# Rows of every fourth expert turned by VectorE in 32x32 squares, and one more shared unit inside the expert loop

## The diff under test

VectorE turns the rows of experts 3, 7, ..., 63. It has a transpose of 32x32 squares within 32 partitions; sixteen instructions, each of 32 partitions by four squares, read from one group of 32 partitions and write to another, so together they turn 128x512. TensorE's transposes and ScalarE's copy are left out for these experts, and the counts of the semaphore between them are of the others alone. VectorE turns expert e' in its loop after hidden and the units of e'-2. LATE is 13, so fourteen units follow the first three of the loop in place of thirteen; by the formula of first_unit they fall on experts 6, 10, 14, 18, 22, 26, 29, 33, 37, 41, 45, 49, 53, 56 in place of 7, 11, 15, 19, 23, 27, 32, 36, 40, 44, 48, 52, 56.

```diff
-LATE = 14
+LATE = 13
+BLK = 32
...
+        def by_blocks(e):
+            return e % 4 == 3
+        def by_tensor(e):
+            return sum(not by_blocks(d) for d in range(e))
...
             def transposes(e):
                 pe.wait_ge(g_in[e % GX], 16 * (e // GX + 1))
                 if e:
-                    pe.wait_ge(gxT_ready, e)
+                    pe.wait_ge(gxT_ready, by_tensor(e))
...
             def gate_up(e):
                 pe.wait_ge(gu_in[e % U], 16 * (e // U + 1))
-                pe.wait_ge(gxT_ready, e + 1)
+                if by_blocks(e):
+                    pe.wait_ge(blocks_ready, e // 4 + 1)
+                else:
+                    pe.wait_ge(gxT_ready, by_tensor(e + 1))
...
-                if e + 1 < E:
+                if e + 1 < E and not by_blocks(e + 1):
                     transposes(e + 1)
                 gate_up(e)
...
-                if e + 1 < E:
+                if e + 1 < E and not by_blocks(e + 1):
                     gx_copy(e + 1)
...
+            def turn_blocks(e):
+                dve.wait_ge(g_in[e % GX], 16 * (e // GX + 1))
+                dve.wait_ge(gu_done, e - 1)
+                for i in range(P // BLK):
+                    for j in range(P // BLK):
+                        last = nc.vector.transpose(
+                            gxT[j * BLK:(j + 1) * BLK, e % 2, :, i * BLK:(i + 1) * BLK],
+                            gx[i * BLK:(i + 1) * BLK, e % GX, 0:D].rearrange("q (c j a) -> q j c a", c=KC, a=BLK)[:, j, :, :])
+                last.then_inc(blocks_ready, 1)
...
                 if e == 1:
                     statistics()
+                if e + 2 < E and by_blocks(e + 2):
+                    turn_blocks(e + 2)
...
-            for t in range(2 * TB, 3 * TB):
+            for t in range(2 * TB + 1, 3 * TB):
                 shared_down(t)
```

More of the change, by code:

```diff
@@ L242, in main_block @@
         g_in = [sem(f"eg_in{u}") for u in range(GX)]
+        blocks_ready = sem("blocks_ready")
         gT_done, gxT_ready, gu_done, eg_ready, hid_ready, dn_done, y_ready = (
@@ L739, in bank_free @@
                     pe.wait_ge(hid_ready, E)
-                    pe.wait_ge(gxT_ready, E)
+                    pe.wait_ge(gxT_ready, by_tensor(E))
                     pe.wait_ge(y_ready, E)
@@ L1104, in gx_copy @@
             def gx_copy(e):
-                act.wait_ge(gT_done, e + 1)
+                act.wait_ge(gT_done, by_tensor(e + 1))
                 if e >= 2:
```

## The computation

```python
gx = xp[buf_tok]                                       # 64 experts x 128 rows x 512
gu = jnp.einsum('ech,ehi->eci', gx, gate_up_proj)      # contracts over the 512 columns
g, u = jnp.split(gu, 2, axis=-1)
hid = jax.nn.silu(g) * u
eo = jnp.einsum('eci,eih->ech', hid, down_proj) * buf_w[..., None]
routed = jnp.zeros((T + 1, h), x.dtype).at[buf_tok.reshape(-1)].add(eo.reshape(-1, h))[:T]
shared = jax.nn.silu(xf @ shared_gate_w.T) * (xf @ shared_up_w.T) @ shared_down_w.T
return (routed + shared).reshape(b, s, h)
```

## Baseline

| what | value |
|---|---|
| median of three runs | 539.35 us (539.1 to 539.52) |
| the profiled execution, its span | 538.66 us, 537.3 us |
| busy: TensorE, VectorE, ScalarE, GpSimd | 521.9, 257.4, 167.5, 226.9 us |
| the stretch 200 to 480 us: TensorE busy | 100%, at full granted clock |
| the transposes' line in the chain of waits | 5% of the span, 64 experts |
| transfers under way, 200 to 470 us | 320 to 344 GB/s, busy share 1.02 to 1.04 |

### One profiled run, no edit

How to read it: one execution, slowest core, us unless ns; L and a number is a source line. 1 busy time by engine, 2 the same in 40 slices (tenths; PEclk the granted TensorE clock), 3 DMA queues, 4 the chain that set the end, 5 groups by cost and what they waited for, 6 DMA issues and landing times.

```text
span 537.3 us, 8210 instructions
## 1 busy us (share of the span) xinstructions
PE 521.9 (97%) x3015; PEld 355.5 (66%) x3015; DVE 257.4 (48%) x681; ACT 167.5 (31%) x344; POOL 226.9 (42%) x221
## 2 busy tenths in 40 slices
PE   6999999889999999999999999999999999999997
PEld 3445544445466878778778787877877877885433
DVE  1887679999922323323233133233233332334583
ACT  4776597776211122121111221221211211210000
POOL 4062153764152154454355453553553653544100
PEclk9999999999999999999999999999999999999999
DMA  9957286869546599999999999999999999987994
GB/s 295 381 187 264 78 274 227 321 196 400 208 135 238 173 299 345 345 329 344 346 281 343 335 313 350 305 330 345 300 345 342 342 338 342 327 166 99 360 414 190
DMA packets 54000, 155.19 MB, mean 289 GB/s; under 512 B 7296, under 2 KB 8832, under 8 KB 52416
## 3 DMA queue, kind: packets, MB, share of 16 engines
q1 hardware_dynamic: 34192, 109.47, 54.6%
q0 software_dynamic: 16320, 40.39, 31.1%
q10 hardware_dynamic: 3440, 4.72, 2.5%
HBM read 116.28 MB, written 38.28 MB: 288 GB/s over the span
## 4 chain that ended last, share of the span: by engine, by line
PE 66%; DVE 13%; DMA 13%; issue 4%; SPq 2%; ACT 2%; POOL 0%; DVEq 0%; POOLq 0%; ACTq 0%
PE bank L887 28%; PE bank L901 9%; DMA out<-y,table 8%; PE bank L756 6%; PE bank L774 6%; PE bank L876 5%; PE bank L908 5%; PE bank L657 4%; DMA raw_down<-in_sh_down 3%; DVE x L1177 2%; DMA gu_w<-out 2%; DVE bn L1180 2%; DVE ones_hi L1242 2%; PE bank L645 1%; SPq L343 1%
## 5 line engine op out<-in xcount | busy, mean ns | idle before, releaser
L887 PE MATMUL bank<-gxT,gu_w 128*128 128x128 f32 x1536 | 182.1, 276 | 0.0
L887 PEld LDWEIGHTS bank<-gxT,gu_w 128*128 128x128 f32 x1536 | 176.6, 192 | 0.3 <-issue 0.3
L1401 DVE TENSOR_TENSOR hidT<-bank,eg 64x128 f32<-64x128 f32 x192 | 55.8, 290 | 185.5 <-ACT eg L1118 183.8
L580 POOL DMA_INDIRECT out<-y,table x33 | 52.1, 1580 | 115.8 <-DVE y L1410 75.7
L756 PE MATMUL bank<-xnT,upT 128*128 128x512 f32 x192 | 88.0, 598 | 1.2 <-ACT sg L1019 0.7
L1108 ACT ACTIVATE gxT<-bank 128x512 f32<-128x512 f32 x64 | 38.2, 597 | 127.0 <-PE bank L876 127.0
L586 POOL DMA_INDIRECT gx<-rows_dram,table x64 | 63.0, 984 | 27.3 <-issue 15.2
L580 POOL DMA_INDIRECT odd_sum<-y,table x31 | 49.0, 1581 | 46.5 <-DMA odd_sum<-y,table 42.2
L1118 ACT ACTIVATE eg<-bank 128x256 f32<-128x256 f32 x64 | 24.5, 383 | 135.6 <-PE bank L887 135.6
L901 PE MATMUL bank<-dn_w,hidT 128*128 128x512 f32 x128 | 65.6, 594 | 0.5 <-DVE hidT L1401 0.5
L756 PEld LDWEIGHTS bank<-xnT,upT 128*128 128x128 f32 x192 | 34.4, 191 | 36.9 <-issue 34.1
(11 more groups left out here) (174 smaller groups left out, 435.1 us busy)
## 6 DMA issues: line engine op xcount, KB each, us to landing
gu_w<-in_gate_up SPq DMA_DIRECT2D x64, 768.0 KB, 10.3
dn_w<-in_down SPq DMA_DIRECT2D x32, 768.0 KB, 11.3
x<-in_x SPq DMA_DIRECT2D x4, 1024.0 KB, 13.8
feat_dram<-feat SPq DMA_DIRECT2D x16, 256.0 KB, 3.6
out<-shid SPq DMA_DIRECT2D x8, 512.0 KB, 4.0
odd_sum<-shid SPq DMA_DIRECT2D x8, 512.0 KB, 4.6
rows_dram<-rows ACTq DMA_DIRECT2D x4, 1024.0 KB, 9.6
gu_w<-out SPq DMA_DIRECT2D x4, 1024.0 KB, 9.7
```

What stands on the lines that cost most here:

```text
L580: pool.indirect_dma_start(sums[lane(e)], bass.IndirectOffsetOnAxis(ap=table[:, e:e + 1], axis=0), y[:, e % YB, :], None, compute_op=ALU.ad ...
L887: last = nc.tensor.matmul(GU[e % 2][:, m * P:(m + 1) * P], gu_w[:, e % U, c, m * P:(m + 1) * P], gxT[:, e % 2, c, :], start=(c == 0), stop ...
L1401: last = nc.vector.tensor_tensor(hidT[h[1], q % 3, h[0], :], GU[v][u[1], u[0] * P:(u[0] + 1) * P], eg[g[1], g[0] * P:(g[0] + 1) * P], ALU. ...
```

## On the chip

New time over old: 1.0104, so slower.

The kernel became slower: 545.0 us median of three runs (544.26 to 545.53) against 539.35, a ratio of 1.0104 with a 95% interval of 1.0081 to 1.0127. The profiled execution has a span of 544.1 us, 6.8 more than the 537.3 before.

A forecast was written before the change was run, and what follows sets the result against it. The prediction took TensorE to bound the loop: 6.6 us of transposes removed, 2.58 us added for a unit, -4.0 us; some 2.8 us of waits left -1.2 us, so 538.2 us, between 535.2 and 543.0.

The forecast's parts named there:

- TensorE bounds the loop: Expert loop: TensorE's pieces follow without a gap until 456.70 us, so shortening its work there moves the end as much.
- a group of transposes is worth 0.44 us: Expert loop, TensorE: removing one group saves 0.44 us; fifteen of sixteen turned experts lie before the handover, 6.6 us.
- One more unit in the loop costs 2.58 us: Expert loop, TensorE: the down unit moved in from the tail adds 2.58 us.
- Sixteen instructions at an estimated 0.27 us: VectorE's turn of one expert: 4.3 us in all, squares ready at about 5.8 us after gate_up of e'-2 ends.
- its own sum: Whole kernel: -4.0 us without new waits, plus some 2.8 us of waits, so -1.2 us and 538.2 us.
- The seven waits: TensorE before gate_up, experts 31 to 59: squares 0.3 us late six times, 1.0 us at expert 59, some 2.8 us.
- What follows the loop gives nothing back: Tail behind the loop: it loses the moved down unit but waits there on transfers, so nothing was credited.
- The way to the other side: VectorE's turn instructions at 0.30 us or more: waits outweigh the 4.0 us; about 547 us at 0.35; slower given 0.29.

The follow-up runs named there:

- the kernel with the short turn: Changed kernel with a turn of four instructions of 128 partitions instead of sixteen of 32, squares staying in their own group; 536.7 us, ratio 0.9955.

## Review

### Why the prediction was wrong

The main cause: TensorE waits for VectorE. VectorE needs 5.04 us for the rows of one expert (a turn: sixteen instructions, each on four squares of 32x32), and from expert 31 on it mostly has less than that before TensorE comes for them. For expert 47 it began at 404.32 us; TensorE was free at 408.51 and had to wait until 409.46. These waits and the slower restart behind each cost 10.4 us in the expert loop. Taking out sixteen groups of TensorE's transposes gave 7.0 back and the unit (a piece of the shared part on TensorE) moved into the loop cost 2.6. That makes 6.0; the loop became 5.7 us longer. When only the fourteen units in the loop were moved, so that each stood just ahead of a turned expert's gate_up, the kernel took 534.69 us in place of 545.0, with the same turns.

Point by point:

- *TensorE bounds the loop, and a group of transposes is worth 0.44 us.* Right. With a turn cut to 0.88 us, which leaves the squares in wrong places, the loop was 4.4 us shorter than before, and 16 x 0.44 less the unit's 2.58 is 4.46.
- *One more unit in the loop costs 2.58 us.* Right: with that alone the loop was 2.6 us longer (336.15 against 333.56).
- *Sixteen instructions at an estimated 0.27 us turn the rows of an expert in 4.3 us.* This is the step that failed. Each takes 0.302 us, they start 0.316 us apart, and sixteen take 5.04. The estimate lay between a 0.25 us instruction in SBUF and 0.30 from PSUM, and neither row was a transpose. With 5.04 us in place of 4.3 its own sum gives 543.3 us, above its range.
- *The seven waits, six of 0.3 and one of 1.0 us, come to 2.8 us.* The right experts and the right arithmetic for TensorE's arrival, but the waits were 0.95 and 1.69 us. (The forecast had the squares ready at about 5.8 us, where 1.35 + 4.3 makes 5.65; the rest has no term in it, and the hand-over from VectorE to TensorE was 0.10 us.) The 0.7 us that the turn is longer go one for one into each of the seven, since it is the last thing that each of them waits for. And each gate_up behind a wait took 2.92 us instead of 2.68, a cost the sum had no term for. Six of 1.19 and one of 1.93 are 9.1; the wait at expert 63 is 1.3 more. The forecast left that expert out, because in the kernel before the chain of waits had by then passed from TensorE to VectorE's scaling and the additions to the sums; after the change TensorE leads it to 487 us.
- *What follows the loop gives nothing back.* It went both ways. In the profiled run of the change it was 2.6 us shorter, the moved unit's whole time; with the unit moved alone 0.9 shorter; in a second build of the change, with only its semaphore made at another place, 0.7 longer. TensorE waited for its last units there for 1.12, 1.82 and 2.75 us, for additions of VectorE that need one of the two sums of the experts' outputs read back, so the reading back and TensorE's own work end close to each other and either can set the end. Behind the wait of 2.75 us the granted clock was 0.50, the lower of its two levels, for some 3 us, and the last units took 1.7 us longer; behind the other two it stayed at 1.00.
- *The way to the other side, 0.30 us or more for one of the sixteen instructions.* This is what came about, at 0.316 us from one to the next; the time lies under the 547 us that it gave for 0.35.

In the profile the loop's 5.7 us, less 2.6 behind it, leave 3.1 of the span's 6.8; the medians differ by 5.65. The rest is a later start of the loop, at 160.8 us against 157.1. Of that 0.8 us is a weight that landed later, and 1.7 us go with a granted clock of 0.91 from 20 to 40 us. The second build of the change took 543.59 us: the loop the same to 0.1 us, the start at 158.1. So the loss in the loop comes again, and the parts around it do not. Why they vary is open. The kernel before took 538.21 to 542.8 us in 36 further runs, 34 of them under 540.4; the second build took 541.98 to 547.54 in eight, and the two longest of these are the ones with a mean granted clock below 0.999 (0.996 and 0.997). The new semaphore alone, added to the kernel before, changed nothing (538.72 us).

### What to carry to other kernels

Work moved from the bottleneck to an idle engine is free only if it ends before the bottleneck comes for it: add up the window between the two uses, not the idle share. VectorE was busy 48% of the span before the change. Still, at six of the waits the time between the end of one gate_up and the next use of the turned rows was 7.42 us, and VectorE needed 3.22 for its earlier work and 5.04 for the turn. If the moved work is a little too long, put other work of the bottleneck into the window, as the shared units were in the run of 534.69 us: the same turns then made the kernel 0.8% faster instead of 1.0% slower. And where sixteen equal instructions stand in a row, their start-to-start time decides, so an error of 0.05 us in one is 0.7 us in each window.

### What was not expected of the hardware

A transpose of 128 partitions by 128 columns costs no more than one of 32 by 128. Its group in the kernel with the short turn:

```profile
L1423 DVE STREAM_TRANSPOSE gxT<-gx 128x128 f32<-128x128 f32 x64 | 14.2, 279 | 0.3
```

That is 279 ns for four times the squares, against 302 ns. The Trainium skill, in the page "VectorE: DVE Perf Modes", section "The three transpose paths", says that VectorE's transpose gives a 4x4 grid of 32x32 blocks turned each for itself, and not a 128x128 transpose; it gives 311 ns for 128x128 in bf16. The 279 ns here, in float32, are near that figure. The change had to move squares between groups of 32 partitions, and so paid sixteen instructions for the squares that four turn in place.

The rate differs more than the length of one. The four in-place instructions take 0.88 us, so they start (0.88 - 0.28) / 3 = 0.20 us apart and overlap; the sixteen take 5.04, so (5.04 - 0.30) / 15 = 0.316 us apart, with no overlap. Whether the change of partition group or the 32 partitions make that difference was not separated: the two kernels differ in both. Other rows of the changed kernel point to the change of group. Two instructions in a row on a single partition, of 128 columns and 270 ns each, overlap as the in-place turns do (timeline):

```profile
501.48 0.47 DVE L1386 TENSOR_REDUCE f<-bank 1x1 f32<-1x128 f32 x2
```

The second starts 0.20 us behind the first, so few partitions alone do not keep two instructions apart. The three that multiply gate_up's two halves use 64 partitions each and write the lower and the upper 64 by turns; they take 0.90 us at 290 ns each, so they start 0.305 us apart, with no overlap. These are other operations, and no run turned squares of 32 partitions in place.
